# Vision-transformer layer with a mixture of experts: routing scatters, attention tail, rank matmuls and the first expert tiles re-arranged

## What was changed

It does these things. (1) In the tail of attention, the output tile (6, 4) goes before the last sums of squares on TensorE, VectorE adds tile 3 earlier, GpSimd splits the second weight chunk before its last powers instead of behind them, and VectorE splits h2 tile 2 before it normalises tile 4; the filler matmuls go from 4 and 2 to 6 and 3. (2) The ranks come from six matmuls over several tiles at once, fed by a zero-padded array `chosen`, and are issued half an `up` step later. (3) The two scatters of the 64-row tile become one of 128 rows: ScalarE copies the second choice's rows to partitions 64 to 127, and VectorE copies their addresses. So there are nine. (4) The transposes of expert tile 1 use a PSUM bank of their own and come ahead of the first expert product, ScalarE instead of VectorE copies the first half of the shared result, and VectorE handles tile 0's hidden rows before three of the additions. (5) VectorE makes the low parts of expert weights two tiles ahead instead of three.

```diff
...
         pick = sb("pick", [P, 2, TILES, EXPERTS])
-        both = sb("both", [P, TILES, EXPERTS], BF16)
+        chosen = sb("chosen", [P, TILES + 2, EXPERTS], BF16)
+        both = chosen[:, 1:TILES + 1, :]
         rconst = sb("rconst", [P, OVER * EXPERTS + EXPERTS * (EXPERTS + 1) + MORE * (EXPERTS - 1)])
...
         scattered = sem("scattered")
+        last_pair = sem("last_pair")
         pe_x = sem("pe_x")
...
-            sp.wait_ge(scattered, 16 * 2 * TILES)
+            sp.wait_ge(scattered, 16 * (2 * TILES - 1))
             for j in range(X_RING):
...
             output_tile(6, 3, 7)
+            output_tile(6, 4, 0)
             pe.wait_ge(dve_stat, 8)
...
             l.then_inc(pe_stat, 1)
-            output_tile(6, 4, 0)
             pe.wait_ge(dve_o, 2 * UNITS)
...
             pe.wait_ge(dve_f, 36)
-            keep_busy(4, 7)
+            keep_busy(6, 7)
             h2_transposes(2)
             h2_transposes(3)
-            keep_busy(2, 7)
+            keep_busy(3, 7)
...
                 pe.wait_ge(picked, 2)
-                for t in range(TILES + 1):
-                    o = ps[:, 7, P + EXPERTS * t:P + EXPERTS * t + EXPERTS]
-                    for q in range(min(t + 1, TILES)):
-                        n = TROWS[q]
-                        l = nc.tensor.matmul(o, (trib if q == t else onesb)[0:n, :], both[0:n, q, :],
-                                             start=q == 0, stop=q == min(t, TILES - 1))
+                ranked = ps[:, 7, P:P + EXPERTS * (TILES + 1)]
+                nc.tensor.matmul(ranked, onesb[:, :], chosen[:, 0:TILES + 1, :], start=True, stop=False)
+                for d in range(2, TILES + 1):
+                    nc.tensor.matmul(ranked[:, EXPERTS * d:], onesb[:, :], chosen[:, 1:TILES + 2 - d, :], start=False, stop=False)
+                l = nc.tensor.matmul(ranked, trib[:, :], chosen[:, 1:TILES + 2, :], start=False, stop=True)
                 l.then_inc(pe_rank, 1)
...
             up(1)
+            up(2, 0, (0,))
             ranks()
-            up(2)
+            up(2, 0, (1,))
             down(0)
...
-                bank = 1 if j == 0 else 5
+                bank = (1, 3, 5)[min(j, 2)]
                 pe.wait_ge(ld_xr[j % X_RING], 16 * (j // X_RING + 1))
...
                 elif j == 1:
+                    pe.wait_ge(dve_h, EARLY)
+                elif j == 2:
                     pe.wait_ge(y_tok, 2)
...
                     pe.wait_ge(y_second, 2)
-                    pe.wait_ge(dve_h, EARLY)
+                elif t == 4:
+                    pe.wait_ge(x_col, 2)
                 for k in range(DC):
...
             down(EARLY - 1)
+            x_transposes(1)
             expert_up(0, 0)
...
             expert_up(0, 1)
-            x_transposes(1)
             for t in range(2, TILES):
...
                 copy(xcol[0][:, j % 2, :, :],
-                     ps[:, 1 if j == 0 else 5, 0:D].rearrange("p (k n) -> p k n", k=DC)).then_inc(x_hi, 1)
+                     ps[:, (1, 3, 5)[min(j, 2)], 0:D].rearrange("p (k n) -> p k n", k=DC)).then_inc(x_hi, 1)
...
             silu(0)
+            act.wait_ge(iota_ready, 3)
+            copy(hx[64:P, TILES - 1, 0:1 + D], hx[0:64, TILES - 1, 1:XW]).then_inc(last_pair, 1)
             for v in range(EARLY):
...
             e_hi = W_RING
+            act.wait_ge(pe_dn, EARLY - 1)
+            for k in range(DC):
+                copy(yT[:, k, 0:HALF], ps[:, 4 + k, 0:HALF]).then_inc(y_first, 1)
+            columns_hi(1)
             act.wait_ge(pe_dn, EARLY)
             copy(yT[:, 0, HALF:TOK], ps[:, 6, 0:HALF]).then_inc(y_second, 1)
-            columns_hi(1)
...
             V.memset(onesb[:], 1.0)
+            V.memset(chosen[:], 0.0)
             V.memset(ntile[:, EXPERTS:], 1.0)
...
             o_lo(15, 0, (1,))
+            late_add(3, 7, 36, rinv)
             mean_shift(slice(0, 2), 1)
...
             mean_squares(64, slice(4, 5), 6).then_inc(dve_stat, 1)
-            late_add(3, 7, 36, rinv)
             late_add(4, 0, 37, rinv)
...
             h2_lo(1)
+            h2_lo(2)
             normalise(4)
-            h2_lo(2)
             h2_lo(3)
...
                 dve.wait_ge(picked, 1)
-                V.tensor_tensor(both[:], pick[:, 0, :, :], pick[:, 1, :, :], ALU.add).then_inc(picked, 1)
+                full = TILES - 1
+                V.tensor_tensor(both[:, 0:full, :], pick[:, 0, 0:full, :], pick[:, 1, 0:full, :], ALU.add)
+                V.tensor_tensor(both[0:64, full, :], pick[0:64, 0, full, :], pick[0:64, 1, full, :], ALU.add).then_inc(picked, 1)
...
                 dve.wait_ge(nearing, 4)
-                V.tensor_tensor(pos[:, :].rearrange("p (i t) -> p i t", i=2), near_at, far_at, ALU.add).then_inc(pos_ready, 1)
+                V.tensor_tensor(pos[:, :].rearrange("p (i t) -> p i t", i=2), near_at, far_at, ALU.add).then_inc(placing, 1)
+                dve.wait_ge(placing, 8)
+                V.tensor_copy(pos[64:P, TILES - 1:TILES], pos[0:64, 2 * TILES - 1:2 * TILES]).then_inc(pos_ready, 1)
                 V.tensor_tensor(past[:], base[0:1, 1:EXPERTS].unsqueeze(1).broadcast_to([1, MORE, EXPERTS - 1]),
                                 firsts[0:1, :, :], ALU.is_le).then_inc(placing, 1)
-                dve.wait_ge(placing, 8)
+                dve.wait_ge(placing, 9)
                 V.tensor_reduce(turn[:], past[:], AX_X, ALU.add).then_inc(placing, 1)
-                dve.wait_ge(placing, 9)
+                dve.wait_ge(placing, 10)
                 V.tensor_copy(owner[:], turn[:]).then_inc(owner_ready, 1)
...
             def columns(j):
-                bank = 1 if j == 0 else 5
+                bank = (1, 3, 5)[min(j, 2)]
                 dve.wait_ge(x_hi, j + 1)
...
             columns(0)
-            dve.wait_ge(pe_dn, EARLY - 1)
-            for k in range(DC):
-                V.tensor_copy(yT[:, k, 0:HALF], ps[:, 4 + k, 0:HALF]).then_inc(y_first, 1)
             dve.wait_ge(pe_dn, EARLY)
...
-            dve.wait_ge(scattered, 16 * 2 * TILES)
+            columns(1)
+            dve.wait_ge(scattered, 16 * (2 * TILES - 1))
             y_add(0)
             y_add(1)
-            columns(1)
+            expert_hidden(0)
             for t in range(2, TILES):
...
             for j in range(SLOT_TILES):
-                expert_hidden(j)
+                if j >= 1:
+                    expert_hidden(j)
                 if 1 <= j < SLOT_TILES - 1:
...
                     result_rows(j - 1)
-                if j + W_RING < SLOT_TILES:
+                if 1 <= j < SLOT_TILES - 2:
                     for half in range(2):
-                        weights_lo(j + W_RING, e_lo, half)
-                if j + W_RING + 1 < SLOT_TILES:
-                    e_lo = dve_expert(j + W_RING + 1)
+                        weights_lo(j + 2, e_lo, half)
+                if 1 <= j < SLOT_TILES - 3:
+                    e_lo = dve_expert(j + 3)
                 if j == 6:
...
             G.tensor_tensor(rlast[:, 0:2], ms[:, 0:2], mhalf[:, 0:2], ALU.pow).then_inc(pool_rinv, 1)
+            split12_lo(1)
...
                 inv_std(t, stat3, 0, rstd3)
-            split12_lo(1)
...
             G.tensor_tensor(prb[:, :, 1:2].rearrange("p t a -> p (t a)"), euler[:], prb[:, :, 0:1].rearrange("p t a -> p (t a)"), ALU.pow).then_inc(exp_ready, 1)
+            pool.wait_ge(h2_ready, 3)
+            pool.wait_ge(h2_late, 2)
             pool.wait_ge(xs_zero, 16)
             pool.wait_ge(pos_ready, 1)
-            pool.wait_ge(h2_ready, 3)
-            pool.wait_ge(h2_late, 2)
-            for t in range(TILES):
+            for t in range(TILES - 1):
                 for i in range(2):
-                    n, c = TROWS[t], TILES * i + t
-                    G.indirect_dma_start(xs_flat, bass.IndirectOffsetOnAxis(pos[0:n, c:c + 1], 0),
-                                         hx[0:n, t, i:i + 1 + D], None).then_inc(scattered, 16)
+                    c = TILES * i + t
+                    G.indirect_dma_start(xs_flat, bass.IndirectOffsetOnAxis(pos[:, c:c + 1], 0),
+                                         hx[:, t, i:i + 1 + D], None).then_inc(scattered, 16)
+            pool.wait_ge(last_pair, 1)
+            G.indirect_dma_start(xs_flat, bass.IndirectOffsetOnAxis(pos[:, TILES - 1:TILES], 0),
+                                 hx[:, TILES - 1, 0:1 + D], None).then_inc(scattered, 16)
             for j in range(SLOT_TILES):
...
```

## What the kernel has to compute

```python
h = layernorm(h + attn(h))
router = xf @ Wg                                # 8 logits a token
top_logits, idx = jax.lax.top_k(router, K)      # K = 2
probs = softmax(top_logits)
w = zeros((n, E)).at[arange(n)[:, None], idx].add(probs)
h = silu(einsum('tc,ech->eth', xf, W1)) * einsum('tc,ech->eth', xf, W2)
y = einsum('eth,ehc,te->tc', h, W3, w)
y = y + (silu(xf @ Ws1) * (xf @ Ws2)) @ Ws3     # shared expert
h = layernorm(h + y)
```

## The kernel as it stood

| | before |
|---|---|
| median of 3 runs | 319.44 us |
| profiled execution, its own time | 321.47 us |
| its span in the trace | 319.6 us |
| mean granted TensorE clock, whole span | 0.978 |
| TensorE busy | 301.5 us (94%) |
| VectorE busy | 221.1 us (69%) |
| ScalarE busy | 169.8 us (53%) |
| GpSimd busy | 150.5 us (47%) |

### Its profile

How to read it: one execution, slowest core, us unless ns; L and a number is a source line. 1 busy time by engine, 2 the same in 40 slices (tenths; PEclk the granted TensorE clock), 3 DMA queues, 4 the chain that set the end, 5 groups by cost and what they waited for, 6 DMA issues and landing times.

```text
span 319.6 us, 6503 instructions
## 1 busy us (share of the span) xinstructions
PE 301.5 (94%) x2249; PEld 288.5 (90%) x2249; DVE 221.1 (69%) x527; ACT 169.8 (53%) x380; POOL 150.5 (47%) x164
## 2 busy tenths in 40 slices
PE   6798998999999999999999999799998999999993
PEld 6788987999999999999999998699887999999982
DVE  2887586757677576775766868568578888886315
ACT  2761455646656466564666644535435788664210
POOL 2263333786756767567775373317700443223214
PEclk9989999999999999999999999769999999999999
DMA  6930499153160611605018000013530222221052
GB/s 216 329 117 34 127 276 308 68 148 124 34 239 2 214 59 33 238 0 205 1 46 333 2 0 3 3 48 110 144 78 18 82 68 66 68 84 36 33 153 87
DMA packets 17816, 33.85 MB, mean 106 GB/s; under 512 B 2780, under 2 KB 11548, under 8 KB 16764
## 3 DMA queue, kind: packets, MB, share of 16 engines
q1 hardware_dynamic: 16572, 30.21, 29.5%
q0 software_dynamic: 1216, 3.28, 2.9%
HBM read 26.91 MB, written 6.57 MB: 105 GB/s over the span
## 4 chain that ended last, share of the span: by engine, by line
PE 78%; DMA 7%; DVE 6%; POOL 2%; ACT 2%; SPq 2%; issue 2%; another core or an unknown queue 0%; POOLq 0%; DVEq 0%; ACTq 0%
PE ps L422 18%; PE ps L424 16%; PE ps L423 16%; PE ps L858 7%; PE ps L553 6%; PE ps L524 4%; DMA qk_raw<-in_wqk 4%; PE ps L576 3%; DMA region<-in_x 2%; PE ps L847 2%; POOL rstd L1864 1%; PE ps L769 1%; PE ps L811 1%; PE ps L538 1%; PE ps L928 1%
## 5 line engine op out<-in xcount | busy, mean ns | idle before, releaser
L1992 POOL DMA_INDIRECT result_scratch<-yrow,slot x16 | 18.9, 1183 | 54.9 <-DVE yrow L1795 51.8
L422 PE MATMUL ps<-hT,qks 128*128 128x288 f32 x128 | 39.4, 308 | 0.8 <-DVE oT L1448 0.8
L423 PE MATMUL ps<-hT,qks 128*128 128x288 f32 x128 | 37.7, 295 | 0.0
L424 PE MATMUL ps<-hT,qks 128*128 128x288 f32 x128 | 37.7, 295 | 0.0
L963 ACT ACTIVATE oT<-ps,cst 128x288 fp32r<-128x288 f32 x32 | 16.0, 501 | 39.0 <-PE ps L424 39.0
L963 ACT ACTIVATE qkT<-ps 128x288 f32<-128x288 f32 x64 | 25.9, 411 | 19.0 <-PE ps L424 19.0
L1905 POOL TENSOR_TENSOR sqs<-sq 128x288 f32<-128x288 f32 x15 | 12.1, 809 | 37.7 <-ACT sq L1035 37.7
L1744 DVE TENSOR_TENSOR weu<-we,weu 128x704 fp32r<-128x704 f32 x32 | 27.3, 886 | 0.6
L1897 POOL TENSOR_TENSOR prob<-prob,rsum 108x648 f32<-108x648 f32 x15 | 19.0, 1269 | 14.3 <-DVE rsum L1408 14.2
L422 PE MATMUL ps<-weu,xcol 128*128 128x352 f32 x64 | 24.9, 389 | 0.3 <-DVE xcol L1771 0.3
L422 PEld LDWEIGHTS ps<-hT,qks 128*128 128x128 f32 x128 | 24.0, 188 | 1.1 <-DVE oT L1448 1.0
(11 more groups left out here) (211 smaller groups left out, 947.5 us busy)
## 6 DMA issues: line engine op xcount, KB each, us to landing
we<-in_wexp SPq DMA_DIRECT2D x8, 1088.0 KB, 5.4
qk_raw<-in_wqk SPq DMA_DIRECT2D x8, 512.0 KB, 6.4
slot_scratch<-zero SPq DMA_DIRECT2D x1, 2064.0 KB, 12.0
xrow<-slot_scratch SPq DMA_DIRECT2D x16, 129.0 KB
v_raw<-in_wv SPq DMA_DIRECT2D x8, 256.0 KB, 2.7
o_raw<-in_wo SPq DMA_DIRECT2D x8, 256.0 KB, 3.3
region<-in_x SPq DMA_DIRECT2D x4, 384.0 KB, 7.6
r<-in_w SPq DMA_DIRECT2D x5, 256.0 KB
```

Source lines behind the costliest of these rows:

```text
L422: nc.tensor.matmul(o, lhs[0], rhs[0], start=first, stop=False)
L423: nc.tensor.matmul(o, lhs[0], rhs[1], start=False, stop=False)
L424: return nc.tensor.matmul(o, lhs[1], rhs[0], start=False, stop=last)
L1992: G.indirect_dma_start(ys_dram, bass.IndirectOffsetOnAxis(slot[:, j:j + 1], 0), yrow[:, j % 3, :], None, bounds_check=2 * TOK + SLOTS - 1) ...
```

## Expected

The prediction took TensorE to bound the kernel, waiting on short VectorE chains between 199 and 246 us. Its terms, 1.0 + 2.8 + 0.6 + 1.3 = 5.7 us, less 0.5 us, gave 314.2 us, range 312.3 to 317.6 us.

## On the chip

Change in run time: -1.6%.

The changed kernel takes 313.54 us (median of 10 runs, 312.73 to 316.01) against 319.09 us for the kernel before (median of 10 runs, 316.82 to 322.04): 5.55 us by the medians. The ratio is 0.9843, with a 95% interval of 0.9809 to 0.9876. It compares fast executions with fast ones, so it is not the quotient of the medians, and it makes the gain 5.0 us (4.0 to 6.1 us).

A forecast was written before the change was run, and what follows sets the result against it.

The forecast's parts named there:

- The wait for the low part of tile 2: Ahead of the first shared-expert matmul: with tile 2's split earlier and GpSimd's split moved away, TensorE starts about 1.0 us sooner.
- The clock: First shared-expert products and routing: the shorter pause keeps the clock at full speed, so 5.6 us halves, 2.8 us less.
- From the routing's end to the second hidden product: VectorE's path of best two, ranks, addresses and second hidden product: ranks come no later at full clock; about 0.6 us less.
- strongest way to the other side: Clock still falls in the routing, six half-speed matmuls (1.4 us) delay ranks, later weight splits stall expert tiles; about 321 us.
- The begin of the expert tiles: At the expert tiles the 1.1 us wait for tile 0's hidden rows goes, and a little beside it; 1.3 us in all.
- Nothing from the ninth scatter and the later weight splits: Nine scatters instead of ten, and expert weights' low parts made later: both have slack and give nothing.
- The 0.5 us taken off for waits that come back: Deduction of 0.5 us from the summed gain of 5.7 us, for waits that come back elsewhere in the kernel.

## Review

### Why the prediction was right in its sum, and where its steps missed

The median fell by 5.55 us (319.09 to 313.54 us), by the ratio of 0.9843 it is 5.0 us (4.0 to 6.1 us), and 314.2 us was forecast. The main cause is two stretches in which TensorE waited on short chains: the end of attention, 1.56 us shorter, and the begin of the expert tiles, 2.14 us shorter, 3.7 us together. They have these lengths in every profile that holds the part in question, whatever the clock did. With only the changes in the tail of attention made in the old kernel the first stretch was 9.63 instead of 11.19 us, and that kernel took 314.06 us (ratio 0.9897, 0.9815 to 0.9979); with only the begin of the expert tiles and the weight splits changed the second was 6.69 instead of 8.83 us, and that kernel took 314.80 us (ratio 0.9888, 0.9792 to 0.9984). The second cause is TensorE's clock behind the first of these waits, 2.46 us in the two profiled executions and less on average.

**The wait for the low part of tile 2 (forecast 1.0 us, measured 1.56 us).** The prediction was that TensorE starts sooner on the shared expert once GpSimd's split no longer runs beside a normalisation on VectorE, and the split of tile 2 no longer stands behind it. The mechanism was right and its size too small. The normalisation took 1.35 us while GpSimd's split of 1.26 us ran beside it; with that split moved away it took 0.40 us. From the transposes ahead of the wait to the first product it takes 1.37 instead of 2.53 us, 1.16 us less. The other 0.40 us was left out of the sum: the transposes themselves start 0.66 us earlier on the trace's clock, of which 0.26 us was there already. The output tile and the add moved forward stand ahead of them, but no run moved these alone. The Trainium skill, "SBUF — State Buffer", section "Who interferes with whom", says that VectorE and GpSimd share a pair of ports that is locked for a whole instruction, and that a VectorE instruction of this kind can be one that needs it. The trace agrees in that 1.35 us fell to 0.40 us; the kernels run here moved the split together with other work, so the lock was not measured by itself, nor how much the new order on VectorE would have given without it.

**The clock (forecast 2.8 us, measured 2.46 us in the profiles).** The step was that a shorter pause keeps TensorE at 2.4 GHz through the first products and the routing, and that this stretch halves. The three profiles that keep the old pauses (the kernel before, and the two in which only the expert tiles or only the ranks and scatters were changed) have the clock at 0.50 from about the end of the pause of 1.3 us, and the routing stretch is 5.36 to 5.70 us. The five with shortened or filled pauses have 1.00 there and 3.13 to 3.16 us. It does not quite halve: the routing matmuls alone go from 3.15 to 1.74 us. With more filler matmuls in the old pauses and nothing moved, the stretch was 3.16 us, so in these profiles it is the idleness of TensorE and not the moved work that brings the clock down. That kernel's time did not fall measurably (ratio 0.9984, 0.9942 to 1.0026); its fillers outlasted the wait by 0.91 us. The Trainium skill, "TensorE: Matmul & The Clock Gate", section "What's actually happening", says that the array's clock is gated by how busy TensorE has been lately; the filler run agrees with that. The old pauses do not bring the clock down every time, though. One execution of the old kernel took 314.43 us at a mean clock of 0.996, which leaves room for only about 2.5 us at 0.50, where the profiled one was low for 10 us.

The profile before overstates this term, therefore. Its mean granted clock was 0.978, while 13 other executions of the same kernel averaged 0.986 on each of two chips (0.9879 and 0.9899 over those that the ratios use); those of the changed kernel averaged 0.9935. A clock 0.0036 to 0.0056 higher over 316 us, taken as time won, is an estimated 1.1 to 1.8 us, or 2.5 us against all 13. Within the old kernel time and clock do go together in nearly this proportion, from 321.23 us at 0.973 to 314.43 us at 0.996. With the 3.7 us of waits this makes 4.8 to 5.5 us, beside the 5.0 us measured by the ratio. That is a reckoning, not a separate measurement. The mean clock also holds falls that lie far from the change: in the profiled executions of both kernels it is at 0.50 for 3.4 us between 14 and 19 us, and in none of the other six.

**From the routing's end to the second hidden product (forecast 0.6 us, measured nothing).** This step missed. It said that at full clock TensorE waits for the picks (the chosen experts), so that the half step of shared-expert products put ahead of the rank matmuls delays nothing. In the changed kernel's profile the clock fell just there, near 205.6 us: the picks were ready at 207.2 us, the ranks began at 208.96 us, and the stretch stayed 7.96 us. The prediction had named this as part of its strongest way to the other side, with 1.4 us as the price of six matmuls at half speed. At full clock the stretch does shrink, to 7.13 us with the ranks put back ahead of the half step, and to 6.75 us with the changes in the tail of attention alone, where TensorE waited 0.43 us for the picks. So about 0.4 us is lost in the rest of the ranks and scatters parts, which add two small VectorE instructions to that chain. The rank matmuls themselves did become shorter, but at full clock VectorE takes up their result only after another instruction, so that gives nothing. With these parts alone in the old kernel the stretch grew from 7.96 to 8.30 us and the time did not fall (ratio 1.0040, 0.9980 to 1.0101).

**The begin of the expert tiles (forecast 1.3 us, measured 2.14 us).** The mechanism was right, and the term too small: it counted the wait of 1.1 us for tile 0's hidden rows and 0.2 us beside it. The rows show where the rest is, first before, then after:

```profile
240.30 0.82 PE L871 MATMUL ps<-ident,yT 128*128 128x128 f32 x6
241.39 0.43 PE L422 MATMUL ps<-weu,xcol 128*128 128x352 f32 x1 [0.28 <-DVE xcol L1771]
...
243.74 0.55 PE L847 MATMUL ps<-ident,ehid 128*128 128x128 f32 x3 [1.12 <-DVE ehid L1789]
...
235.64 0.82 PE L876 MATMUL ps<-ident,yT 128*128 128x128 f32 x6
236.21 0.41 PE L424 MATMUL ps<-weu,xcol 128*128 128x352 f32 x1
...
237.26 0.49 PE L851 MATMUL ps<-ident,ehid 128*128 128x128 f32 x3
```

The transposes of tile 1 left this stretch for the one before, 0.25 us. And each wait cost about 0.24 us more than its idle time. Without a wait the next product starts 0.57 us after the six transposes that last 0.82 us, so the rows overlap by 0.25 us; with one it starts 1.09 us after them, which is 0.52 us more for an idle time of 0.28 us. The wait of 1.12 us cost 1.36 us in the same way.

**Nothing from the ninth scatter and the later weight splits (as forecast).** The transposes of the first rows read back never waited for them, before or after, and with the weight splits late the rest to the end was 73.15 us, against 73.18 us before.

**The 0.5 us taken off for waits that come back.** The changed kernel's profile has 0.44 us more in the last stretch, with a wait of 0.5 us for the results read back from DRAM. But that stretch is 73.15 to 73.90 us over eight profiles. The same wait, 0.5 to 0.6 us, is in the three longest of them, and the longest of all, 73.90 us, belongs to the old kernel with nothing but fillers added. So no run shows a wait that comes back because of the change; what sets this one off stays open.

So the forecast came close partly by luck. Two terms were too small by 0.56 and 0.84 us, one of 0.6 us was worth nothing, and the clock term of 2.8 us, read from one execution with a low clock, was 1.0 to 1.7 us above what the averages give.

### What to carry to other kernels

When TensorE stands idle on a short chain of another engine and the granted clock is low right behind it, count the wait twice: the idle time, and the work behind it at half speed; a run with fillers in the pause tells the second from the first. Fillers only repair the clock, and too many push the work back (0.91 us here), so shortening the chain was worth more. Compare the granted clock over several executions before taking a clock term from one trace, and compare stretches between marks in the traces rather than the medians alone where the clock wanders.

### What the runs showed that I had not expected

How long the clock stays low differs: about 10 us in the kernel before (203.0 to 213.3 us), about 3.3 us in the changed kernel (205.6 to 208.9 us), and a kernel that had full clock through the routing could still lose it right behind the routing, without any idle time in between; with fewer fillers it fell near 203.2 us, 0.4 us behind the routing. In the profiles of the two other kernels with the same tail of attention, the tail part alone in the old kernel and the changed kernel with the ranks put back ahead of the half step, it did not fall there at all. What decides between the two stays open.
